# Second attention's O accumulated in one PSUM bank, its entry reordered and filled, MH32 in four buffers, and the exit and end chains in halves

## The edit

MH32 gets four buffers in place of two, and VectorE waits for GpSimd four products back. O of one head lies in one bank, of 65 columns for each of the four tiles, and the bank alternates from head to head; the PV of one tile is three products (of 65, 64 and 65 columns) in place of two (of 129 and 65). The copy by ScalarE and the add by VectorE are gone. In the entry of the second attention, one score maximum moves behind, the order of the second head's maxima is changed, and products whose result nobody reads ("fill") stand where TensorE waits. The exit (last head's O to the router) and the end (last expert product to the store) run in two halves of 256 rows, also with fills in the exit. In the last group of the experts the weights' product stands ahead of the down product. The core of the diff, with cuts:

```diff
-        MH32 = sb("MH32", [P, 2, GT], F32, moe)
+        MH32 = sb("MH32", [P, 4, GT], F32, moe)
...
+        def fill(count, bank):
+
+            for _ in range(count):
+                nc.tensor.matmul(PS[:, bank, :], WG[0][:, 0, 0:P], XTH[0][:, 0:GT], start=True, stop=True)
+
         def route_turn(pe, s, g):
 
+            claim_c(pe, s["s2"], g + 1)
+            if g == NG:
+                fill(5, C_BANK)
             pe.wait_ge(s["s16"], g + 1)
-            claim_c(pe, s["s2"], g + 1)
             bank = PS[0:80, C_BANK, :].bitcast(F16)
             for i in range(TG):
                 last = nc.tensor.transpose(bank[:, i * P:(i + 1) * P], S16[:, i, :], ID16[:, :])
@@ -1079,6 +1088,42 @@
...
             gi = moe_routed(r, span, KEEP)
+            if r <= MOE_ALONE:
+                moe_down_pe(pe, s, r - MOE_LAG, span)
             if gi is not None:
                 route_turn(pe, s, gi)
-            m = r - 2
...
+            moe_weights_pe(pe, s, r - 2, span)
+            if r > MOE_ALONE:
+                moe_down_pe(pe, s, r - MOE_LAG, span)
...
+        def turn_last_pe(pe, s):
+            for b, tiles in enumerate(HALVES):
+                pe.wait_ge(s["yt"], NG + 1 + b)
+                for i in range(tiles.start, tiles.stop):
+                    last = nc.tensor.transpose(PS[:, (MG_BANK, MU_BANK)[b], i * P:(i + 1) * P],
+                                               YTM[:, i * P:(i + 1) * P], ID32[:, :])
+                last.then_inc(s["ft"], 1)
+
+        def evac_last_act(a, s):
+            for b, (bank, cols) in enumerate(moe_sums(NG)):
+                a.wait_ge(s["down"], PAIRS * (NG + 1) + b)
+                nc.scalar.mul(YTM[:, cols], PS[:, bank, cols], 0.5 / ALPHA).then_inc(s["yt"], 1)
+
+        def add_last_dve(v, s):
+            for b, (tiles, cols) in enumerate(zip(HALVES, COLS)):
+                v.wait_ge(s["ft"], NG + 1 + b)
+                xg = X[:, tiles, :].rearrange("p t c -> p (t c)")
+                nc.vector.tensor_tensor(xg, xg, PS[:, (MG_BANK, MU_BANK)[b], cols], ALU.add).then_inc(s["x"], 1)
 
         def moe_act(a, s, r, half, span, kv):
...
-                if m >= 2:
-                    v.wait_ge(s["h"], m - 1)
+                if m >= 4:
+                    v.wait_ge(s["h"], m - 3)
...
-        early_list = [(0, pos) for pos in range((NG - 1) * TG)] + [(1, 0)]
-
-
-        early_count = {(35, 0): 2, (35, 1): 1, (36, 0): 1, (36, 1): 2, (38, 1): 2, (39, 1): 3, (40, 1): 2}
+        early_list = [(0, pos) for pos in range((NG - 1) * TG)]
+
+
...
-        second_n = [0, 0, 1, 2, 2, 3, 4, 4, 5, 6, 6, 7, 8, 8, 9]
+        second_n = [0, 1, 1, 2, 3, 3, 4, 5, 5, 6, 6, 7, 8, 8, 9, 9]
...
+            pause_fill(3)
...
+            pause_fill(6)
...
+        early_fills = {38: 9, 39: 2, 40: 4}
+
+        def pause_fill(count):
+
+            for _ in range(count):
+                nc.tensor.matmul(PS[:, MU_BANK, :], WG[0][:, 0, 0:P], XTH[0][:, 0:GT], start=True, stop=True)
+
...
+        def exit_pe(pe, s):
+            m = chain(5).sem
+            pe.wait_ge(s["mx"], HEADS * USTEPS)
+            fill(3, M_BANK)
+            for b, tiles in enumerate(HALVES):
+                pe.wait_ge(s["post"], HEADS + b)
+                for i in range(tiles.start, tiles.stop):
+                    last = nc.tensor.transpose(PS[:, HALF_BANK[b], i * P:(i + 1) * P],
+                                               AO[:, i, (ROUNDS - 1) * P:ROUNDS * P], ID32[:, :])
+                last.then_inc(s["aot"], 1)
+            fill(1, M_BANK)
+            for b, tiles in enumerate(HALVES):
+                pe.wait_ge(s["aolo"], ROUNDS + b)
+                for i in range(tiles.start, tiles.stop):
+                    last = split3(PS[:, W_BANK, i * C:(i + 1) * C], [t[:, i * P:(i + 1) * P] for t in (AOH, AOL)],
+                                  [t[:, ROUNDS - 1, :] for t in WO1], start=False, skip_group_check=True)
+            last.then_inc(s["wo"], 1)
+            fill(23, M_BANK)
+            for b, tiles in enumerate(HALVES):
+                for i in range(tiles.start, tiles.stop):
+                    pe.wait_ge(m["xn"], nf(5, 0) * TG + i + 1)
+                    last = nc.tensor.transpose(PS[:, HALF_BANK[b], i * P:(i + 1) * P], chain(5).xn[:, i, :],
+                                               ID32[:, :])
+                last.then_inc(m["xp"], 1)
+                if b == 0:
+                    fill(2, M_BANK)
+            fill(3, M_BANK)
+
+        def exit_act(a, s):
+            m = chain(5).sem
+            a.wait_ge(s["wo"], ROUNDS - 1)
+            for b, cols in enumerate(COLS):
+                a.wait_ge(s["aot"], ROUNDS + b)
+                nc.scalar.copy(AOH[:, cols], PS[:, HALF_BANK[b], cols]).then_inc(s["aohi"], 1)
+            for b, cols in enumerate(COLS):
+                a.wait_ge(m["xp"], nf(5, 0) + 1 + b)
+                nc.scalar.copy(XTH[1][:, cols], PS[:, HALF_BANK[b], cols]).then_inc(m["xthi"], 1)
+
...
+        def exit_pool(pool, s):
+            m, r = chain(5), nf(5, 0)
+            for b, tiles in enumerate(HALVES):
+                pool.wait_ge(s["ovar"], b + 1)
+                nc.gpsimd.tensor_tensor(RS[:, tiles], VE[:, tiles], NHALF[:, tiles], ALU.pow).then_inc(s["orstd"], 1)
+            for b, tiles in enumerate(HALVES):
+                pool.wait_ge(m.sem["var"], var_count(5, 0) + b)
+                nc.gpsimd.tensor_tensor(m.rs[:, tiles], m.ve[:, tiles], NHALF[:, tiles], ALU.pow)\
+                    .then_inc(m.sem["rstd"], 1)
+
+        def exit_dve(v, s):
+            m, r = chain(5), nf(5, 0)
+            h = HEADS - 1
+            o = PS[:, O_BANK + h % 2, 0:TG * (D1 + 1)].rearrange("p (t n) -> p t n", n=D1 + 1)
+            v.wait_ge(s["av"], HEADS * USTEPS)
+            nc.vector.reciprocal(RC[:, 0:TG], o[:, :, D1]).then_inc(s["rc"], 1)
+            v.wait_ge(s["rc"], h + 1)
+            for b, tiles in enumerate(HALVES):
+                rc = RC[:, tiles].rearrange("p (t o) -> p t o", o=1).broadcast_to([P, TG // 2, D1])
+                nc.vector.tensor_tensor(AO[:, tiles, h * D1:(h + 1) * D1], o[:, tiles, 0:D1], rc, ALU.mult)\
+                    .then_inc(s["post"], 1)
+            for b, cols in enumerate(COLS):
+                v.wait_ge(s["aohi"], ROUNDS + b)
+                nc.vector.tensor_tensor(AOL[:, cols], PS[:, HALF_BANK[b], cols], AOH[:, cols], ALU.subtract)\
...
-                    if st == 0:
-                        pe.wait_ge(s["mrow"], uu + 1)
...
+                    if st == 0:
+                        pe.wait_ge(s["mrow"], uu + 1)
...
-                    if vst == 0 and vu:
-                        pe.wait_ge(s["oev"], vu)
-                    w = 2 * D1 + 1
-                    v, r = V1[:, vst, :], vst % RP
+                    if vst == 0 and vu >= 2:
+                        pe.wait_ge(s["post"], vu - 1)
+                    v, r, bank = V1[:, vst, :], vst % RP, PS[:, O_BANK + vu % 2, :]
                     for i in range(TG):
-                        bank = PS[:, O_BANK + i // 2, :]
-                        o = (i % 2) * w
-                        nc.tensor.matmul(bank[:, o:o + w], PH[:, r, i * P:(i + 1) * P], v,
-                                         start=vst == 0 and i % 2 == 0, stop=False, skip_group_check=True)
-                        last = nc.tensor.matmul(bank[:, o + D1:o + w], PL[:, r, i * P:(i + 1) * P], v[:, D1:w],
+                        o, high, low = i * (D1 + 1), PH[:, r, i * P:(i + 1) * P], PL[:, r, i * P:(i + 1) * P]
+                        nc.tensor.matmul(bank[:, o:o + D1 + 1], high, v[:, D1:2 * D1 + 1],
+                                         start=vst == 0 and i == 0, stop=False, skip_group_check=True)
+                        nc.tensor.matmul(bank[:, o:o + D1], high, v[:, 0:D1], start=False, stop=False,
+                                         skip_group_check=True)
+                        last = nc.tensor.matmul(bank[:, o:o + D1 + 1], low, v[:, D1:2 * D1 + 1],
                                                 start=False, stop=vst == USTEPS - 1, skip_group_check=True)
                     last.then_inc(s["av"], 1)
-                rnd = round_at(uu)
+                rnd = round_at(uu) if uu < HEADS else None
...
-                if st == A1["o_ev"] and 0 <= uu - 1 < HEADS:
-                    a.wait_ge(s["av"], uu * USTEPS)
-                    if uu - 1:
-                        a.wait_ge(s["post"], uu - 1)
-                    wd = 2 * (2 * D1 + 1)
-                    nc.scalar.copy(OS[:, 0:2 * wd].rearrange("p (b n) -> p b n", b=2),
-                                   PS[:, O_BANK:O_BANK + 2, 0:wd]).then_inc(s["oev"], 1)
                 if st == A1["q_ev"] and query_at(uu) is not None:
...
-                    os = OS[:, 0:TG * (2 * D1 + 1)].rearrange("p (t n) -> p t n", n=2 * D1 + 1)
-                    ot = OT[:, 0:TG * D1].rearrange("p (t n) -> p t n", n=D1)
+                if 0 <= h < HEADS - 1:
```

(130 more changed lines are left out.)

32 lines of the change are left out of this document (18 added, 14 removed).

## What the kernel has to compute

```python
def _L1_attn_ref(x, Wq, Wkv, Wo, norm_w, norm_b, out_norm_w, out_norm_b):
    xn = layer_norm(x, norm_w, norm_b)
    q = xn @ Wq
    k, v = split(xn @ Wkv)              # one k and v of 64 columns for all 8 heads
    attn = softmax(q @ k.T * SCALE)     # 256 rows in the original shapes, here 2048 of one batch
    return layer_norm((attn @ v) @ Wo, out_norm_w, out_norm_b)

def _L1_ffn_ref(x, router_weight, gate_up_proj, gate_up_proj_bias, down_proj, down_proj_bias):
    topk_w, topk_i = top_k(x @ router_weight, 2)          # of 16 experts
    gate, up = ...                                        # x @ gate_up_proj + bias, clamped
    act = (up + 1.0) * gate * sigmoid(gate * ALPHA)
    return sum over experts of scores * (act @ down_proj + down_proj_bias)

x = x + 0.5 * _L0_ffn_ref(_layernorm(x))
x = x + _L0_attn_ref(_layernorm(x))
x = x + 0.5 * _L0_ffn_ref(_layernorm(x))
x = x + 0.5 * _L1_ffn_ref(x)
x = x + _L1_attn_ref(x)
x = x + 0.5 * _L1_ffn_ref(x)
```

## Where the time went without the edit

| what | before |
| --- | --- |
| median of 3 runs | 1020.62 us (1020.07 to 1021.43) |
| the profiled execution | 1020.77 us, span of its slowest core 1019.0 us |
| TensorE busy | 934.1 us (92%) |
| VectorE busy | 714.6 us (70%) |
| ScalarE busy | 700.7 us (69%) |
| GpSimd busy | 692.1 us (68%) |
| granted TensorE clock, mean | 0.974 of full |

### Its profile

How to read it: one execution, slowest core, us unless ns; L and a number is a source line. 1 busy time by engine, 2 the same in 40 slices (tenths; PEclk the granted TensorE clock), 3 DMA queues, 4 the chain that set the end, 5 groups by cost and what they waited for, 6 DMA issues and landing times. The chain is left out here.

```text
span 1019.0 us, 17310 instructions; the slowest of 8 cores (1016.2 to 1019.0 us)
## 1 busy us (share of the span) xinstructions
PE 934.1 (92%) x5806; PEld 410.9 (40%) x5806; DVE 714.6 (70%) x1319; ACT 700.7 (69%) x1218; POOL 692.1 (68%) x724
## 2 busy tenths in 40 slices
PE   5989999999999999999999999999978689999946
PEld 2434433333333334333333354444433245665522
DVE  5797577777787777777776444654477788888655
ACT  5856566666676667766676765666578469999825
POOL 3978567677678777877777754646544268888833
PEclk9999999999999999999999999999999689999969
DMA  9600100000000000000000000000000000000000
GB/s 240 156 1 1 32 1 1 10 23 1 1 15 18 1 1 23 10 2 1 1 1 2 1 1 1 1 1 1 1 1 1 0 1 2 2 2 2 2 1 11
DMA packets 20008, 14.59 MB, mean 14 GB/s; under 512 B 5040, under 2 KB 17232, under 8 KB 19920
## 3 DMA queue, kind: packets, MB, share of 16 engines
q1 hardware_dynamic: 19920, 13.48, 5.0%
HBM read 10.06 MB, written 0.26 MB: 10 GB/s over the span
## 5 line engine op out<-in xcount | busy, mean ns | idle before, releaser
L799 POOL TENSOR_TENSOR HL<-H,HH 128x512 f16<-128x512 f32 x171 | 202.7, 1189 | 165.4 <-ACT HH L757 165.0
L1781 DVE TENSOR_REDUCE MX<-PS 128x2 f32<-128x1024 f32 x128 | 156.0, 1219 | 12.2 <-PE PS L1763 11.8
L745 ACT ACTIVATE SG<-PS 128x512 f32<-128x512 f32 x141 | 84.3, 598 | 95.8 <-PE PS L360 95.2
L1774 ACT ACTIVATE P<-PS 128x1024 f32<-128x1024 f32 x128 | 132.1, 1032 | 25.7 <-PE PS L1757 25.6
L880 DVE SCALAR_TENSOR_TENSOR H<-SG,PS 128x512 f32<-128x512 f32 x115 | 78.6, 684 | 97.7 <-PE PS L360 56.4
L1605 POOL TENSOR_TENSOR PL<-P,PH 128x512 f16<-128x512 f32 x109 | 125.4, 1172 | 30.4 <-ACT PH L1583 28.5
L742 ACT ACTIVATE SG<-PS 128x512 f32<-128x512 f32 x115 | 68.6, 596 | 72.7 <-PE PS L360 71.8
L757 ACT CAST HH<-H 128x512 f16<-128x512 f32 x171 | 105.1, 615 | 16.4 <-DVE H L880 16.4
L787 POOL TENSOR_TENSOR H<-H,GE 128x512 f32<-128x512 f32 x85 | 108.1, 1272 | 0.0
L358 PE MATMUL PS<-XTH,WU 128*128 128x512 f16 x256 | 97.7, 382 | 7.1 <-DVE H L880 7.1
L793 POOL TENSOR_TENSOR HL<-H,HH 128x512 f16<-128x512 f32 x85 | 98.3, 1157 | 6.8
(11 more groups left out here) (276 smaller groups left out, 2074.7 us busy)
## 6 DMA issues: line engine op xcount, KB each, us to landing
WST<-in_L_ffn_Wg SPq DMA_DIRECT2D x8, 256.0 KB, 5.6
WST<-in_L_ffn_Wu SPq DMA_DIRECT2D x8, 256.0 KB, 5.6
WST<-in_L_ffn_Wd SPq DMA_DIRECT2D x8, 256.0 KB, 7.2
KR<-KQ SPq DMA_DIRECT2D x48, 32.0 KB, 1.9
QA<-KQ SPq DMA_DIRECT2D x48, 32.0 KB, 1.9
X<-in_L_attn_x SPq DMA_DIRECT2D x4, 256.0 KB, 7.5
RMD<-in_L_ffn_down_proj SPq DMA_DIRECT2D x1, 512.0 KB, 8.7
RWQ<-in_L_attn_Wq SPq DMA_DIRECT2D x1, 256.0 KB, 4.3
```

The source lines that it names most:

```text
L745: nc.scalar.activation(SG[:, n % 2, :], PS[:, ffn_bank(n, 0), :], ACT.Tanh, scale=0.5)\
L799: nc.gpsimd.tensor_tensor(HL[:, m % 4, :], H32[:, m % 4, :], HH[:, m % 4, :], ALU.subtract).then_inc(s["h"], 1)
L1774: nc.scalar.activation(P0[:, k % PRING, :, :], PS[:, S0_BANK:S0_BANK + 2, :], ACT.Exp, scale=float(D0) ** -0.5).then_inc(s["p32"], 1)
L1781: nc.vector.reduce_max(MX0[:, u % 2, i, 2 * pair:2 * pair + 2], PS[:, M0_BANK:M0_BANK + 2, :], AX.X)\
```

## A guess before measuring

TensorE was taken to bound the steady heads, GpSimd close behind, and latencies the exit. The terms 5.3 - 0.5 + 1.0 + 3.0 + 2.5 + 2.0 + 1.0 gave 14.3 us gained, so 1006.3 us, range 999 to 1015.

## On the chip

New time over old: 0.9856, so faster.

The changed kernel took 1006.61 us (median of 5 runs), the kernel before 1020.62 us: a ratio of 0.9856, 95% interval 0.9842 to 0.9870, so 14 us faster. The profiled execution took 1006.12 us, its slowest core 1004.2 us.

A forecast was written before the change was run, and what follows sets the result against it.

The forecast's parts named there:

- O without the copy: Steady heads: a head's first PV no longer waits for ScalarE's copy of O, 0.76 us per head, 5.3 us for seven.
- the third product: PV of each tile: three products instead of two should fit in the same 0.09 us; 0.5 us of loss in all.
- The strongest way that the forecast named to a slower kernel: 512 PV tiles: 0.03 us start each, 15 us; badly placed fills 3 us; about 1024 us; chance of slower 0.05.
- The exit in halves and at full clock: Last head's O to router: halves overlap engines in two crossings, full clock halves transposes of 1.11 us; 3.0 us together.
- the copy and the add: Exit: ScalarE's copy of O, 0.59 us, and the add behind it are gone; 1.0 us gained.
- The clock after the router: Gate and up products after the router: if fills hold the clock at 1.0, they save about 2.5 us.
- The entry: Entry of the second attention, partly TensorE and partly VectorE's maxima: fills holding the clock save about 2.0 us.
- Ring of four and end in halves: Last experts and end: four MH32 buffers and the end run in halves give about 1.0 us together.

## Afterwards

### Why the total was right and several of its terms were not

The change gained 14 us (1020.62 to 1006.61), and about half of it comes from one thing: TensorE no longer waits for ScalarE to copy O out before the next head's first product. The forecast of 1006.3 us met the time, and its main claim, that O in one bank is the largest item, held. Most of the other terms were off, in both directions, and cancelled; that the total came within 0.3 us is luck.

- **Main cause, O without the copy: forecast 5.3 us less 0.5 for the third product; measured 6.75 us in the heads, the third product taken off already.** With O changed alone in the kernel before, it took 1013.5 and 1014.4 us against 1020.3 to 1022.15, about 7 of the 14 us, and the seven heads between the first and the last reciprocal went from 125.52 to 118.77 us, exactly as in the full change. The mechanism was right, the size too small. The forecast divided a wait of 3.8 us in 100 us by five copies and had 0.76 us per head, but those are four waits of 0.94 us; the fifth wait, 0.74 us, stood under GpSimd's name and went too. TensorE idled 1.02 us in a mean head of 19.02 and is now busy without a gap. Of the 6.75 us, 6.4 are shorter heads and 0.3 the copy gone from between the last product and the reciprocal.
- **The third product: forecast 0.5 us, measured 1.35 us over seven heads.** Split alone, in the kernel before, it made a steady head 0.24 us longer, 0.004 us for each of 64 tiles. It is a small cost of each further product, not a start of 0.03 us of its own. The strongest way that the forecast named to a slower kernel, 15 us for such starts and 1024 us in the end, rested on that and was wrong. The Trainium skill, "TensorE: Matmul & The Clock Gate", section "Wait — 56ns, not 53.3ns?", states a fixed cost of about 2.5 ns per matmul at the full clock; the trace's 4 ns for one more product agrees in kind and is somewhat larger.
- **The exit in halves and at full clock: forecast 3.0 us, beside 1.0 for the copy and the add; the stretch from the last reciprocal to the router's logits fell by 1.64 us.** Of that 0.3 is the add and 0.4 the fills, which leaves 0.9 for the halves. The step that failed was taking the crossings between engines for most of the chain. On the slowest cores the first crossing, from the reciprocal to the first norm's statistics, did shrink by 2.2 us, with add and clock; the two norms took 6.65 us before and 6.39 after, as VectorE is busy through them; and the last crossing, to the router, grew by up to 0.4 us on the cores where the clock fell in spite of the fills, and shrank by 0.2 where it held.
- **The clock after the router: forecast 2.5 us; taking the fills out cost 0.07 us there.** The size failed outright. Without the fills, with TensorE's mean clock at 0.66 in 5 us at the router on the slowest core, the stretch from logits to last copy took 22.30 us in place of 22.23. The forecast read a TensorE without a pause as the bound, but its slow products run beside the router's chain on VectorE, ScalarE and GpSimd, which took 4.0 us from the logits at either clock. The term isn't nothing: in the kernel before, the clock stayed low for 4.7 us and more after the logits, and the transposes came 0.5 to 0.85 us after that chain was done. With the old last pass the stretch took 23.8 us on cores where the clock came back early and 24.8 where it came back late.
- **The entry: forecast 2.0 us, measured 4.2.** The forecast gave all of it to the fills. Taken out one at a time, the fills are worth 2.5 us, the place of the weights' product 1.65 and the changed order of the maxima 0.8; that is 0.8 more than the whole, so they overlap.
- **The weights' product ahead of the down product: not in the sum at all.** Put back alone it cost 0.44 us before the second add, 1.65 in the entry and 1.31 in the last experts, 3.4 us together, and the time rose from 1006.1 to 1007.8 us. This filled most of the place of the 2.5 us that the clock did not give. The forecast had no term for it.
- **Ring of four and end in halves: forecast 1.0 together; the ring gives 0.66 in the last experts, and the time from the start of the last copy to the end fell by 0.81.** Slightly small, right in kind. With the buffers of MH32 back at two, the time itself did not move (1005.8 and 1006.7 us).

The time follows the slowest core. By the stretches the median core gained 16.2 us, and the slowest core of the profiled execution 14.8. How far the slowest core stands above the median changes from one execution to the next, so that a forecast added up from stretches of one core meets the time to well under a microsecond only by chance.

### What to carry to other kernels

Read the bound of a stretch from all idle time of the saturated engine there, not from the one wait with a name: here 1.02 us a head and not 0.76. Before giving time for a faster clock, ask whether the slow work stands beside a chain on other engines that is as long, and for how long the clock is low: only what sticks out past the chain counts. On an engine that works in order, look at what stands behind an instruction that waits: moving one ready product ahead of a waiting one shortened three stretches by 3.4 us here and added no work, in part perhaps because TensorE's clock came back sooner. Halving a chain pays where engines hand over, and little where one engine is busy throughout or a step costs nearly the same for half the data.

### What the runs showed of the hardware

Small products with a weight load of their own run close together: 64 and 65 columns start 0.030 us apart in the last PV of the changed kernel, and 128 columns in its output projection 0.055 to 0.06 us:

```profile
963.21 0.19 PE L1712 MATMUL PS<-V,PH 128*128 128x65 f16 x1
963.24 0.19 PE L1714 MATMUL PS<-V,PH 128*128 128x64 f16 x1
963.27 0.20 PE L1716 MATMUL PS<-V,PL 128*128 128x65 f16 x1
...
966.58 0.22 PE L358 MATMUL PS<-WO,AOH 128*128 128x128 f16 x1
966.64 0.22 PE L359 MATMUL PS<-WO,AOH 128*128 128x128 f16 x1
```

The Trainium skill, "TensorE: Matmul & The Clock Gate", section "Back-to-back issue gap", gives about 81 ns a matmul for sustained pairs of weight load and matmul at 128 columns. This trace has 55 to 60 ns, and the measurement decides.

The fills hold the clock of the exit on some cores and not on others, in one execution of one program. The windows of the slowest core (first fence, core 4) and of core 3 (second fence), around the second norm:

```profile
972.00:974.00 2.00, 0.21 (x1) 0.00 (x0) 1.88 (x11) 0.00 (x0) 0.81 (x2) 1.00 0.00 0
974.00:976.00 2.00, 1.85 (x7) 1.13 (x8) 1.38 (x5) 0.37 (x1) 0.64 (x1) 0.59 0.00 0
976.00:978.00 2.00, 2.00 (x18) 0.92 (x17) 0.57 (x2) 0.37 (x1) 0.00 (x0) 0.55 0.00 0
```

```profile
970.00:972.00 2.00, 1.00 (x5) 0.47 (x5) 1.60 (x9) 0.37 (x1) 0.72 (x1) 1.00 0.00 0
972.00:974.00 2.00, 1.68 (x20) 0.85 (x20) 0.89 (x3) 0.37 (x1) 0.00 (x0) 1.00 0.00 0
```

On core 4 TensorE had run the 23 fills to their end and then had next to nothing to do for 1.9 us; soon after, the clock fell to its lower level for about 3.5 us. On core 3 TensorE paused for the same 1.9 us and the clock held. It fell so on six of the eight cores. The exit took 13.42 us on core 4 and 12.75 on core 3, so even where nothing in the program differs cores need different times, though this is only 0.7 of the 3.8 us by which these two cores' spans differ. A power of 128x2 elements on GpSimd takes 0.70 to 0.74 us, one of 128x4 1.01 to 1.02: half the elements cost seven tenths.
